# A new order of the steps of a turn on four engines

**Trace summary.** How to read it: one execution, slowest core, us unless ns; L and a number is a source line. 1 busy time by engine, 2 the same in 40 slices (tenths; PEclk the granted TensorE clock), 3 DMA queues, 4 the chain that set the end, 5 groups by cost and what they waited for, 6 DMA issues and landing times.

```text
span 918.8 us, 23404 instructions
## 1 busy us (share of the span) xinstructions
PE 833.0 (91%) x7263; PEld 680.8 (74%) x7264; DVE 652.4 (71%) x1427; ACT 499.8 (54%) x1429; POOL 504.1 (55%) x1040
## 2 busy tenths in 40 slices
PE   4499999999999999999999999999759999999994
PEld 3367777767777777777677777777449999999994
DVE  3678888888888888888888888887524454444541
ACT  3356666666666666666666666665423343433431
POOL 2455456555556555565555565556235666666662
PEclk9989999999999999999999999999969999999998
DMA  6001111100011100001111011000001111111110
GB/s 213 23 25 30 31 30 32 57 29 29 29 29 46 41 29 29 29 30 57 29 29 29 29 51 36 29 29 6 13 24 36 35 40 34 40 40 34 40 40 17
DMA packets 29501, 33.91 MB, mean 37 GB/s; under 512 B 5440, under 2 KB 26882, under 8 KB 29474
## 3 DMA queue, kind: packets, MB, share of 16 engines
q1 hardware_dynamic: 25250, 25.01, 9.0%
q0 software_dynamic: 4224, 8.56, 3.0%
HBM read 25.14 MB, written 8.55 MB: 37 GB/s over the span
## 4 chain that ended last, share of the span: by engine, by line
PE 41%; DVE 40%; issue 9%; ACT 5%; DMA 2%; SPq 1%; POOL 0%; ACTq 0%; POOLq 0%; DVEq 0%
PE bank L1093 28%; PE bank L1100 9%; DVE mx L857 9%; DVE bank L859 5%; DVE vbd L931 4%; DVE rot L939 4%; DVE x L908 4%; PE bank L1243 4%; DVE p0n L889 3%; ACT p L581 3%; DVE l_att L963 2%; DVE qk L919 2%; DVE att L867 1%; DVE h L983 1%; ACT x1hi L563 1%
## 5 line engine op out<-in xcount | busy, mean ns | idle before, releaser
L441 POOL TENSOR_TENSOR rot<-qk,trig 128x256 f32<-128x256 f32 x64 | 58.7, 937 | 111.9 <-DVE qk L919 111.9
L859 DVE TENSOR_TENSOR bank<-bank,mx 128x512 f32<-128x512 f32 x128 | 89.5, 700 | 4.4
L857 DVE TENSOR_REDUCE mx<-bank 128x8 f32<-128x512 f32 x128 | 87.4, 683 | 3.4 <-PE bank L1291 2.4
L387 POOL TENSOR_TENSOR tick<-nhalf 1x1 f32<-1x1 f32 x261 | 54.2, 207 | 65.0 <-DVE probs L1043 41.8
L1100 PEld LDWEIGHTS bank<-cst,probs 128*128 128x128 f32 x512 | 58.8, 141 | 40.8 <-issue 22.7
L1093 PE MATMUL bank<-mlp_hi,dense_hi 128*128 x264 | 87.8, 335 | 1.4 <-DVE dense_lo L1037 1.1
L1093 PE MATMUL bank<-qkv_hi,x1hi 128*128 128x512 f32 x192 | 85.0, 443 | 0.0
L459 POOL TENSOR_TENSOR kexp<-ckT,cst 128x1024 f32<-128x1024 f32 x32 | 61.5, 1922 | 42.9 <-PE bank L1291 42.9
L1100 PE MATMUL bank<-cst,probs 128*128 128x128 f32 x512 | 80.9, 281 | 3.9 <-ACT probs L670 3.0
L1093 PE MATMUL bank<-mlp_lo,dense_hi 128*128 x264 | 84.4, 322 | 0.0
L395 POOL TENSOR_TENSOR rstd<-v,nhalf 128x1 f32<-128x1 f32 x129 | 72.9, 565 | 10.1
(11 more groups left out here) (220 smaller groups left out, 2497.8 us busy)
## 6 DMA issues: line engine op xcount, KB each, us to landing
xcT<-in_xcT SPq DMA_DIRECT2D x32, 192.0 KB, 2.4
mlp_raw<-in_mlp_w SPq DMA_DIRECT2D x32, 134.0 KB, 2.4
xin<-in_x SPq DMA_DIRECT2D x32, 128.0 KB
h_rows<-h SPq DMA_DIRECT2D x32, 128.0 KB, 1.7
cin<-in_ctx SPq DMA_DIRECT2D x32, 64.0 KB
mlp_lo<-in_qkv_w SPq DMA_DIRECT2D x2, 768.0 KB, 7.5
mlp_lo<-in_l_w SPq DMA_DIRECT2D x1, 640.0 KB, 4.5
kself<-h_rows,gi POOLq DMA_INDIRECT x33, 2.9
```

What stands on the lines that cost most here:

```text
L387: gp.tensor_tensor(tick[:, n:n + 1], nhalf[0:1, :], nhalf[0:1, :], ALU.add)
L441: gp.tensor_tensor(dst[:, :, lo:lo + HD // 2], src[:, :, hi:hi + HD // 2], trig[:, HD + lo:HD + lo + HD // 2].unsqueeze(1).to_broadcast([P ...
L857: ve.tensor_reduce(ms, s3, AX.X, ALU.max).then_inc(m_done[h], 1)
L859: ve.tensor_tensor(s3, s3, ms.unsqueeze(2).to_broadcast([P, HH, SEQ]), ALU.subtract).then_inc(done[h], 1)
```

**Starting point.**

| what | value |
|---|---|
| time, median of 3 runs | 920.72 us (920.32 to 921.26) |
| time of the profiled execution | 920.6 us |
| span of the profiled execution | 918.8 us |
| mean granted clock of TensorE, as a share of full speed | 0.982 |
| busy over the span: PE, DVE, ACT, POOL | 91%, 71%, 54%, 55% |
| chain that ended last, by engine | PE 41%, DVE 40%, issue 9%, ACT 5% |
| the first stage | to about 645 us |
| the second stage | from about 690 us to the end |

**Task.**

```python
# L0
memory_proj = memory @ W_mem
attn = softmax(hidden @ memory_proj.T / sqrt(D))
memory_context = attn @ memory_proj
gate = sigmoid(concat(hidden, memory_context) @ W_gate.T + b_gate)
x = rmsnorm(hidden + gate * memory_context)
# L1; vm says per token which expert is taken
q, k, v = split(where(vm, rms(x) @ v_qkv, rms(x) @ l_qkv), 3)
q, k = apply_rotary(q, k)
ctx = sdpa(q, k, v, causal=True)                    # 16 heads of 16
h = x + where(vm, ctx @ v_dense, ctx @ l_dense)
h = h + sdpa(rms(h) @ cq_w, ck, cv, causal=False) @ cdense_w   # ck, cv = split(memory @ ckv_w)
mi = rms(h)
out = h + where(vm, silu(mi @ v_gate) * (mi @ v_up) @ v_down,
                    silu(mi @ l_gate) * (mi @ l_up) @ l_down)
```

**Modification.** Only the order of the steps in the turn lists of GpSimd, ScalarE, VectorE and TensorE changes, and with it for some steps the pair that a turn handles (the k of `do`). No step is added, removed or rewritten. ScalarE's list now spans five pairs instead of four, so it has one turn more at the end. Since the lists run in a cycle, a step that goes from the end of a list to its start with k one higher keeps its place.

```diff
@@ -462,14 +462,14 @@
                                  ALU.mult).then_inc(kexp2_done, 1)
 
             def body(do):
-                do(expand_self, 2)
-                do(slot_of, 3)
-                do(rstd_h1, 3)
-                do(rstd_x1, 1)
                 do(expand_cross, 2)
                 do(rotate2, 1)
                 do(fuse, 0)
                 do(rstd_fused, 0)
+                do(expand_self, 1)
+                do(rstd_x1, 0)
+                do(rstd_h1, 2)
+                do(slot_of, 3)
 
             turns(pool, body, 4)
 
@@ -683,39 +683,39 @@
                 sc.activation(mlp_hi[:, bass.ds(j * MLP_PART, MLP_PART)], mlp_raw[p][:, :], ACT.Copy).then_inc(rawhi_done, 1)
 
             def body(do):
+                do(exp_cross(1), 4)
+                do(copy_p2T(0), 4)
+                do(context_high, 1)
+                do(copy_p2T(1), 4)
+                do(att_high, 3)
+                do(tanh, 1)
+                do(mlp_high, 1)
+                do(square_fused, 1)
+                do(catt_high, 4)
+                do(copy_kT, 2)
+                do(copy_ckT, 2)
+                do(copy_qT, 2)
+                do(copy_cv, 2)
                 do(l_of_v, 2)
-                do(square_h1, 3)
                 do(copy_h1T, 3)
-                do(mlp_high, 0)
+                do(x1_high, 1)
+                do(copy_cqT, 3)
                 do(square_x1, 1)
                 do(x_high, 0)
-                do(copy_cqT, 3)
+                do(square_h1, 3)
                 do(exp_self(0), 2)
-                do(l_of_k, 1)
                 do(exp_self(1), 2)
                 do(exp0, 0)
                 do(split_qkv(0), 0)
+                do(split_qkv(1), 0)
+                do(l_of_k, 1)
                 do(copy_pT(0), 2)
+                do(copy_pT(1), 2)
+                do(exp_cross(0), 3)
                 do(l_of_q, 1)
                 do(split_dense, 1)
-                do(copy_pT(1), 2)
-                do(exp_cross(0), 3)
-                do(context_high, 0)
-                do(exp_cross(1), 3)
-                do(copy_p2T(0), 3)
-                do(copy_p2T(1), 3)
-                do(tanh, 0)
-                do(split_qkv(1), 0)
-                do(att_high, 2)
-                do(square_fused, 0)
-                do(copy_qT, 1)
-                do(copy_kT, 1)
-                do(catt_high, 3)
-                do(copy_ckT, 1)
-                do(copy_cv, 1)
-                do(x1_high, 0)
-
-            turns(act, body, 4)
+
+            turns(act, body, 5)
 
 
             def square_row(s, p):
@@ -988,35 +988,35 @@
                 ve.tensor_tensor(mlp_lo[:, part], mlp_raw[p][:, :], mlp_hi[:, part].bitcast(F32), ALU.subtract).then_inc(rawlo_done, 1)
 
             def body(do):
-                do(mlp_low, 1)
-                do(add_dense, 3)
                 do(norm_x1, 1)
                 do(catt_low, 4)
-                do(x1_low, 1)
                 do(add_cross, 4)
                 do(add_vv, 2)
+                do(x1_low, 1)
                 do(shift_self(0), 2)
                 do(scale_xW, 0)
                 do(shift_self(1), 2)
                 do(max0, 0)
                 do(read_tables, 0)
                 do(x_low, 0)
+                do(shift_cross(0), 3)
+                do(norm0, 0)
                 do(add_vk, 1)
-                do(norm0, 0)
-                do(shift_cross(0), 3)
+                do(shift_cross(1), 3)
                 do(copy_p0T, 0)
-                do(shift_cross(1), 3)
+                do(split_qkv(0), 0)
+                do(split_qkv(1), 0)
                 do(add_vq, 1)
+                do(divide_self, 2)
                 do(context_low, 0)
-                do(split_qkv(0), 0)
                 do(rotate1, 1)
-                do(divide_self, 2)
-                do(rotate, 1)
+                do(att_low, 2)
                 do(gate_context, 0)
                 do(read_counts, 0)
-                do(split_qkv(1), 0)
-                do(att_low, 2)
+                do(mlp_low, 0)
                 do(divide_cross, 3)
+                do(rotate, 1)
+                do(add_dense, 2)
                 do(split_dense, 1)
                 do(number_slots, 1)
 
@@ -1315,38 +1315,38 @@
                 split3(B[7][:, P:P + D], catthi, cattlo, cd_hi, cd_lo, D, 1, lambda k: slice(0, D), lambda: None).then_inc(cd_ready, 1)
 
             def body(do):
+                do(scores_self(0), 2)
+                do(scores_self(1), 2)
+                do(project_cq, 3)
                 do(project_mem, 0)
                 do(set_tables, 0)
-                do(project_cq, 3)
                 do(project_k, 1)
                 do(scores0, 0)
                 do(scores_cross(0), 3)
                 do(scores_cross(1), 3)
                 do(flip_probs(0), 2)
+                do(flip_probs(1), 2)
                 do(project_q, 1)
-                do(flip_probs(1), 2)
                 do(flip_p0, 0)
-                do(gate_x, 0)
-                do(attend0, 0)
                 do(weigh_self(0), 2)
                 do(weigh_self(1), 2)
                 do(flip_probs2(0), 3)
+                do(attend0, 0)
+                do(gate_x, 0)
+                do(flip_probs2(1), 3)
+                do(flip_att, 2)
                 do(gate_ctx, 0)
                 do(count, 0)
-                do(flip_probs2(1), 3)
-                do(flip_att, 2)
                 do(weigh_cross(0), 3)
                 do(weigh_cross(1), 3)
-                do(flip_qk, 1)
                 do(project_dense, 2)
                 do(flip_catt, 3)
+                do(flip_qk, 1)
                 do(project_ckv, 1)
                 do(project_v, 1)
+                do(project_cdense, 3)
+                do(flip_h1, 2)
                 do(flip_x1, 0)
-                do(flip_h1, 2)
-                do(project_cdense, 3)
-                do(scores_self(0), 1)
-                do(scores_self(1), 1)
 
             turns(pe, body, 4)
 
```

**Predicted.** The prediction took the first stage to be bound by a chain alternating between PE and DVE. Of 1.1 us off DVE, about half, 0.5 us, would shorten each of 32 turns: 16 us, giving 905 us, 80% between 890 and 922.

**After the run.** The kernel now needs 3.4% more time.

The new order is slower: 951.0 us median of 4 runs (950.77 to 954.85) against 920.71 us before (920.32 to 921.26), a ratio of 1.0339 (95% interval 1.0327 to 1.0351). The profiled execution of the new order took 954.85 us, with a span of 953.0 us.

What follows compares the result with a forecast made beforehand.

Steps and rivals of the forecast that it cites:

- puts p0n behind a shift, which clears kexp by about a microsecond: First stage, DVE: p0n, 0.83 us inside kexp, would start later and largely escape it, taking 0.55 us a turn off DVE.
- I priced a collision by its excess: First stage, DVE: rotate1, p0n and x compared with 0.69 us for 128x512 free of GpSimd; collisions cost some 1.8 us a turn.
- its term of the sum: First stage, DVE: p0n's 0.55 us in the sum 0.55 + 0.3 + 0.3 = 1.1 us off DVE a turn.
- That x and rotate1, VectorE's half of the rotation, would gain: First stage, DVE: x and rotate1 would each lose 0.3 us a turn, rotate1 keeping part of its collision with GpSimd.
- x might still be hit by kself: First stage, DVE: x runs about when kself starts, since flip_qk now stands behind the dense product; no separate size given.
- The whole gain: First stage: about half of 1.1 us off DVE shortens the turn, 0.5 us a turn, 32 x 0.5 = 16 us.
- The bound of 1.0 us a turn: First stage, PE: its own busy time leaves at most 1.0 us a turn to gain, 33 us in all.
- The other side named: First stage: late qkr makes flip_qk, kT copy, kself, scores_self close the turn late; 0.3 us a turn lost, 930 us; slower 0.16.

**Why the prediction was wrong.**

The prediction was 905 us, faster with a chance of 0.76. The kernel became slower, 951.0 us against 920.7.

**The main cause.** In the new order p0n, the VectorE operation that normalises the probabilities of the first attention, with both inputs in SBUF, takes 2.5 us on average instead of 0.8. It begins just before GpSimd's 1.9 us expansion of the cross attention's keys (kexp) and ends only after it, and TensorE waits about 1.9 us for it in nearly every turn. With nothing changed but p0n's input, read from PSUM, the new order took 876.9 us, 74 us less; this run computes other values. Two runs that compute the same values took back 65 us each: with `slot_of`, GpSimd's store of indices, put ahead of its wait for ScalarE, 886.4 us, and with kexp moved behind GpSimd's half of the rotation 886.2 us. With GpSimd's new list alone in the old kernel, the time was 963.3 us.

**The step that failed: the new order "puts p0n behind a shift, which clears kexp by about a microsecond".** This was to take 0.55 us off VectorE in each turn. It failed on both engines. In one turn of the new order, TensorE's cross scores (L1291), GpSimd's kexp and VectorE's p0n:

```profile
418.14 1.09 PE L1291 MATMUL bank<-kexp,cqT 64*64 64x512 f32 x8
...
420.79 2.81 DVE L889 TENSOR_TENSOR p0n<-p,rs 128x128 f32<-128x128 f32 x1
...
421.52 1.91 POOL L459 TENSOR_TENSOR kexp<-ckT,cst 128x1024 f32<-128x1024 f32 x1
```

- kexp did not stay where it was. It had started as soon as the cross scores were done. In the new list it stands behind `rstd_x1`, which waits up to 3.4 us for ScalarE's square of x1, then `rstd_h1`, then `slot_of` with its 1.07 us DMA instruction. Measured from the end of the cross scores, its start moved from 0.1 us to 2.3 us (419.23 to 421.52 us).
- p0n hardly moved: from 1.4 us behind the end of the cross scores to 1.6 us. The shift that now stands ahead of it took the place of a wait, 0.52 us in the turn before, for ScalarE's exponential:

```profile
401.57 0.16 DVE L886 RECIPROCAL rs<-sum 128x1 f32<-128x1 f32 x1 [0.52 <-ACT p L581]
```

So p0n came from 1.2 us behind kexp's start to 0.7 us ahead of it, where it meets the whole instruction. The microsecond was not there either: with kexp back on time, in the run with `slot_of` put forward, p0n came 1.3 to 1.4 us behind kexp's start and took 0.67 us on average, 0.15 us less than before. I had read the GpSimd list for what its steps collide with, and not for what they now wait behind.

**The price of a meeting.** I priced a collision by its excess in the old trace, 0.5 to 0.7 us. For p0n and x (the normalised sum) that was the rest of a 1.9 us GpSimd instruction more than a microsecond under way. p0n, arriving as it starts, pays all of it: its term of the sum, a gain of 0.55 us a turn, came out as a loss of 1.7. The traces agree with what the Trainium skill states (SBUF — State Buffer, "Who interferes with whom"): a DVE instruction with two SBUF inputs contends with a GpSimd instruction that reads SBUF, and the loser blocks fully rather than sharing; p0n ended about 0.15 us after kexp's end whether it began 1.2 us behind its start (0.83 us long) or 0.6 us ahead of it (2.67 us long). The same section gives the lock to whoever issues first. The recorded starts do not show that for p0n, which began first by 0.6 us and was the one held.

**What the stall brought with it.** TensorE's idle gap of 2 us was followed, in about a third of the turns, by a stretch of 3 to 7 us at the half clock. In the turn from 420.4 us, the 32 matmuls of `weigh_self` right behind the gap take 1.93 us instead of 1.13, the granted clock over that window is 0.85, and the turn lasts 22.9 us from one DMA instruction of GpSimd to the next instead of 20.6.

```profile
403.33 1.13 PE L1243 MATMUL bank<-vbd,probsT 128*64 128x34 f32 x32
...
424.05 1.93 PE L1243 MATMUL bank<-vbd,probsT 128*64 128x34 f32 x32
```

In the runs with p0n freed the clock was 1.00 throughout the middle of this stage. Over 23 turns (88.67 to 566.74 us) the mean is 20.8 us, and 21.0 without the two spared ones. Against 18.0 with p0n freed, 2.4 us are the excess of a turn at full clock, 1.9 of them TensorE's wait for p0n, and some 0.6 us go with the clock.

**Right in kind, too small.** That x and rotate1, VectorE's half of the rotation, would gain was right: rotate1 fell from 1.25 to 0.90 us, about the 0.3 us that I counted, and x from 1.21 to 0.48 us, where I counted 0.3. That x might still be hit by kself, GpSimd's expansion of the self attention's keys, was not borne out; x begins 0.1 to 0.3 us ahead of kself, and it is kself that grew, from 1.91 to 2.06 us on average. The whole gain was put at 16 us, p0n's part included. With p0n read from PSUM in both orders, the new one is ahead by 28.8 us; with `slot_of` put forward and p0n still meeting kexp's end, it is 34 us ahead of the kernel before. The turn before was 19.4 us and not 19.2, and TensorE was busy 18.4 us of it (367.48 us in 20 turns) and not 18.1. The bound of 1.0 us a turn that I took from TensorE's busy time was no bound: with p0n freed a turn takes 18.0 us on average with 17.7 busy, 1.4 us less than before, so that TensorE's busy time itself shrank by 0.6 us with no matmul fewer.

**The other side named.** A chain over qkr (the rotated queries and keys), `flip_qk` and kself was to cost 0.3 us a turn. It exists: TensorE waits about 0.45 us for kself in half of the turns. It is no reason for the loss, since it stands in the 876.9 us run too.

**Left open.** Which part of the 28.8 us is the shorter x and rotate1 and which TensorE's own order was not taken apart, nor why TensorE's busy time shrank. Why only some of the gaps of 2 us were followed by the half clock was not tested either.

**What to carry to other kernels.**

When an order changes, place each colliding pair by its new releasers on both engines, not by moving one of the two; a short VectorE operation on two SBUF tensors that begins shortly ahead of a long GpSimd one can be held to its end. Price a possible meeting at the whole length of the GpSimd instruction, and ask whether TensorE waits for the result. Steps without urgency, like a store of indices, belong in an in-order engine's idle time, not between a late wait and a long instruction: here moving that one line was worth 65 us.

**What the runs showed that I had not expected.**

- kexp holds p0n before its own recorded start. Where kexp follows the DMA instruction without a gap, a p0n that began 0.87 us before kexp's start, and ended 0.58 us before it, took 0.29 us. One that began 0.73 us before it (420.79 against 421.52 us), and would have been done 0.44 us before, was held to kexp's end, and so was one that began 0.82 us before it (88.67 us, 2.90 us long). kself, which starts after a wait, did not reach back like this: x began 0.1 to 0.3 us before it and took 0.48 us, and kself was the longer the closer they were (1.91 us long at 0.31 us, 2.12 us at 0.12 us). Why was not tested, nor whether kexp really begins earlier than its record says.
- GpSimd's indirect DMA instruction (1.07 us) did not hold p0n at all where kexp did not follow it: with kexp moved behind the rotation, p0n took 0.29 us, mostly at offsets of 0.30 and 0.50 us into it. This agrees with what the Trainium skill gives as inferred (SBUF — State Buffer, "Who interferes with whom"), that such an operation takes only the read side of the shared pair and the writing of descriptors needs the other.
- With a gap of 2 us on TensorE in each turn the half clock came back in about a third of the turns, each time within 3 us behind the gap, while with the gaps of the old order, about 0.4 us each and 1.0 us at most, it stayed at 1.00.
